# Expert layers of a routed feed-forward: first layer computed transposed, with its weights stationary

## The diff under test

The first layer takes a 128-column block of w1 or w2 as the stationary operand and the transposed rows (128 columns) as the moving one. Its result has hidden units on partitions and rows on columns, four blocks side by side in one PSUM bank, from twelve matmuls instead of three. SiLU and the gate product work on the same shape as before, 128x256. The hidden values are then in the layout that the second layer takes as stationary operand: the two 32-bit transposes and their PSUM banks are left out, and the high and low parts are made from SBUF. The first layer's results rotate through four banks instead of two.

```diff
@@ TensorE, expert_in
-                    b4, b2 = (k8 - 1) % 4, (k8 - 1) % 2
-                    nc.tensor.matmul(bank[b2][:, :], xt_sb[:, b4, 0:P], w12_hi[:, bass.ds(expert, 1), :], start=True, stop=False)
-                    nc.tensor.matmul(bank[b2][:, :], xt_sb[:, b4, P:2 * P], w12_hi[:, bass.ds(expert, 1), :], start=False, stop=False)
-                    nc.tensor.matmul(bank[b2][:, :], xt_sb[:, b4, 0:P], w12_lo[:, bass.ds(expert, 1), :], start=False, stop=True).then_inc(h_ps, 1)
+                    b4 = (k8 - 1) % 4
+                    xh, xl = xt_sb[:, b4, 0:P], xt_sb[:, b4, P:2 * P]
+                    for m in range(2 * H // P):
+                        to = bank[b4][:, m * P:(m + 1) * P]
+                        wh = w12_hi[:, bass.ds(expert, 1), m * P:(m + 1) * P].rearrange("p a n -> p (a n)")
+                        wl = w12_lo[:, bass.ds(expert, 1), m * P:(m + 1) * P].rearrange("p a n -> p (a n)")
+                        nc.tensor.matmul(to, wh, xh, start=True, stop=False)
+                        nc.tensor.matmul(to, wh, xl, start=False, stop=False)
+                        last = nc.tensor.matmul(to, wl, xh, start=False, stop=True)
+                    last.then_inc(h_ps, 1)
@@ TensorE, expert_out
-                if at_least(i, 2) and before(i, SLOTS + 2):
-                    t, b4, b2 = i - 2, (k8 - 2) % 4, k8 % 2
-                    pe.wait_ge(hid_done, t + 1)
-                    for k in range(2):
-                        last = nc.tensor.transpose(bank[2 + b2][:, k * P:(k + 1) * P], hid_sb[:, b4, k * P:(k + 1) * P], id32[:, :])
-                    last.then_inc(ht_ps, 1)
-                    pe.wait_ge(ht_lo_done, t + 1)
+                    pe.wait_ge(hid_lo_done, t + 1)
-                        hh, hl = ht_hi[:, b4, k * P:(k + 1) * P], ht_lo[:, b4, k * P:(k + 1) * P]
+                        hh, hl = hid_hi[:, b4, k * P:(k + 1) * P], hid_lo[:, b4, k * P:(k + 1) * P]
@@ ScalarE, expert
-                    nc.scalar.activation(act_sb[:, k8 % 4, :], bank[k8 % 2][:, 0:H], ACT.Silu).then_inc(act_done, 1)
+                    nc.scalar.activation(act_sb[:, k8 % 4, :], bank[k8 % 4][:, 0:H], ACT.Silu).then_inc(act_done, 1)
-                    act.wait_ge(ht_ps, i)
-                    nc.scalar.copy(ht_hi[:, (k8 - 1) % 4, :], bank[2 + (k8 - 1) % 2][:, 0:H]).then_inc(ht_hi_done, 1)
+                    act.wait_ge(hid_done, i)
+                    nc.scalar.copy(hid_hi[:, (k8 - 1) % 4, :], hid_sb[:, (k8 - 1) % 4, :]).then_inc(hid_hi_done, 1)
@@ VectorE, gate_and_split
-                    nc.vector.tensor_tensor(hid_sb[:, b4, :], act_sb[:, b4, :], bank[b4 % 2][:, H:2 * H], ALU.mult).then_inc(hid_done, 1)
+                    nc.vector.tensor_tensor(hid_sb[:, b4, :], act_sb[:, b4, :], bank[b4][:, H:2 * H], ALU.mult).then_inc(hid_done, 1)
-                    dve.wait_ge(ht_hi_done, i - 1)
-                    nc.vector.tensor_tensor(ht_lo[:, b4, :], bank[2 + b4 % 2][:, 0:H], ht_hi[:, b4, :], ALU.subtract).then_inc(ht_lo_done, 1)
+                    dve.wait_ge(hid_hi_done, i - 1)
+                    nc.vector.tensor_tensor(hid_lo[:, b4, :], hid_sb[:, b4, :], hid_hi[:, b4, :], ALU.subtract).then_inc(hid_lo_done, 1)
```

More of the change, by code:

```diff
@@ L180, in graph_attention_moe @@
         xt_sb = mask_flat[:, 0:4 * CH].rearrange("p (b n) -> p b n", b=4)
-        ht_hi = mask_flat[:, 1024:1024 + 4 * H].rearrange("p (b n) -> p b n", b=4)
-        ht_lo = mask_flat[:, 2048:2048 + 4 * H].rearrange("p (b n) -> p b n", b=4)
+        hid_hi = mask_flat[:, 1024:1024 + 4 * H].rearrange("p (b n) -> p b n", b=4)
+        hid_lo = mask_flat[:, 2048:2048 + 4 * H].rearrange("p (b n) -> p b n", b=4)
         ya_sb = qk_hi[:, :, :, :].rearrange("p g a n -> p (g a n)").bitcast(F32)
@@ L230, in graph_attention_moe @@
         xt_ps, xt_done, h_ps, act_done, hid_done = sem("xt_ps"), sem("xt_done"), sem("h_ps"), sem("act_done"), sem("hid_done")
-        ht_ps, ht_hi_done, ht_lo_done, y_ps, y_done = sem("ht_ps"), sem("ht_hi_done"), sem("ht_lo_done"), sem("y_ps"), sem("y_done")
+        hid_hi_done, hid_lo_done, y_ps, y_done = sem("hid_hi_done"), sem("hid_lo_done"), sem("y_ps"), sem("y_done")
         y_stored = [sem(f"y_stored{b}") for b in range(8)]
```

## The computation

```python
x = x + _L0_gnn_ref(_layernorm(x), adj, Wq, Wk)          # 3327 x 128
...
probs = softmax(x @ gate_w + gate_b)                      # 16 experts
top_probs, top_idx = top_k(probs, 2)                      # renormalised to sum 1
h1 = einsum('bsd,edh->bseh', x, w1)                       # 128 -> 256
h2 = einsum('bsd,edh->bseh', x, w2)
hidden = silu(h1) * h2
expert_out = einsum('bseh,eho->bseo', hidden, w3)         # 256 -> 128
x = x + sum over the two experts of top_prob * expert_out
```

## Where the time went without the edit

| what | value |
|---|---|
| median of 3 runs | 542.73 us (542.01 to 543.2) |
| span of the profiled execution | 544.0 us |
| busy share PE, DVE, ACT, POOL | 78%, 78%, 59%, 53% |
| expert stage, first to last scatter | starts 416.43 to 524.01 us |
| starts of the four loop turns on PE | about 457, 470.2, 483.0, 495.8 us |
| tile pitch inside a turn (L729 starts 475.23, 476.62, 478.02) | 1.40 us |
| second-layer matmuls L753 to L755, pitch in the chain | about 0.06 us |
| granted clock 420 to 445 us, 445 to 512 us | 0.93, 1.00 |
| PE busy of 20.00 us, 470 to 490 us | 18.55 us |

### Profiler output for the unedited kernel

How to read it: one execution, slowest core, us unless ns; L and a number is a source line. 1 busy time by engine, 2 the same in 40 slices (tenths; PEclk the granted TensorE clock), 3 DMA queues, 4 the chain that set the end, 5 groups by cost and what they waited for, 6 DMA issues and landing times.

```text
span 544.0 us, 13935 instructions
## 1 busy us (share of the span) xinstructions
PE 426.6 (78%) x4192; PEld 343.3 (63%) x4193; DVE 422.7 (78%) x1177; ACT 321.5 (59%) x792; POOL 287.5 (53%) x302
## 2 busy tenths in 40 slices
PE   2787898978787887888797869697868788999930
PEld 1565787867676776777686758586735455566620
DVE  5899989879696978888787878787966885666626
ACT  1776566665565646564566565556646566777830
POOL 4548533455545444545363636383646777666640
PEclk9999999899999898989799999898989899999975
DMA  8302585454545362727272637301032243322129
GB/s 253 135 2 66 167 331 178 141 169 140 169 124 184 101 208 69 240 65 241 61 214 95 202 106 192 116 20 39 26 85 65 74 140 93 87 70 73 60 58 318
DMA packets 43951, 70.40 MB, mean 129 GB/s; under 512 B 5066, under 2 KB 27229, under 8 KB 43796
## 3 DMA queue, kind: packets, MB, share of 16 engines
q1 hardware_dynamic: 34740, 54.00, 32.2%
q0 software_dynamic: 5776, 14.38, 8.4%
q10 hardware_dynamic: 3408, 1.70, 1.0%
HBM read 60.29 MB, written 10.82 MB: 131 GB/s over the span
## 4 chain that ended last, share of the span: by engine, by line
PE 28%; DVE 23%; issue 17%; POOL 13%; DMA 10%; ACT 6%; ACTq 1%; DVEq 1%; POOLq 1%; SPq 0%
DVE p_lo L1011 7%; DMA w_raw<-in_L_ffn_w_dram 6%; POOL routed_rows L498 5%; DVE mask L1004 5%; PE o_ps L648 5%; PE bank L729 2%; PE bank L742 2%; ACT p_full L855 2%; PE o_ps L649 2%; PE bank L618 2%; ACT p_hi L856 2%; PE bank L613 2%; PE bank L731 2%; PE bank L730 2%; PE bank L614 2%
## 5 line engine op out<-in xcount | busy, mean ns | idle before, releaser
L648 PE MATMUL o_ps<-f_aug,p_hi 128*128 128x257 f16 x676 | 137.7, 283 | 62.1 <-DVE p_lo L1011 60.7
L1011 DVE TENSOR_TENSOR p_lo<-p_full,p_hi 128x512 f16<-128x512 f32 x169 | 138.9, 822 | 45.1 <-ACT p_hi L856 41.4
L855 ACT ACTIVATE p_full<-bank 128x512 f32<-128x512 f32 x169 | 101.1, 598 | 91.3 <-PE bank L618 91.1
L649 PE MATMUL o_ps<-f_aug,p_lo 128*128 128x129 f16 x676 | 127.4, 225 | 0.0
L648 PEld LDWEIGHTS o_ps<-f_aug,p_hi 128*128 128x128 f16 x676 | 67.6, 100 | 81.2 <-DVE p_lo L1011 71.7
L856 ACT ACTIVATE p_hi<-bank 128x512 f16<-128x512 f32 x169 | 100.5, 594 | 0.0
L613 PE MATMUL bank<-qk_hi 128*128 (+1 forms) x338 | 94.4, 279 | 1.7 <-DVE mask L1004 1.7
L618 PE MATMUL bank<-id,mask 128*128 128x128 f16 x676 | 95.1, 223 | 0.0
L614 PE MATMUL bank<-qk_lo,qk_hi 128*128 (+1 forms) x338 | 94.4, 279 | 0.0
L615 PE MATMUL bank<-qk_hi,qk_lo 128*128 (+1 forms) x338 | 94.4, 279 | 0.0
L1004 DVE TENSOR_SCALAR mask<-adj_sb 128x512 f16<-128x512 int32 x169 | 92.9, 555 | 0.5 <-DMA adj_sb<-in_adj_dram 0.5
(11 more groups left out here) (189 smaller groups left out, 878.2 us busy)
## 6 DMA issues: line engine op xcount, KB each, us to landing
adj_sb<-in_adj_dram SPq DMA_DIRECT2D x24, 768.0 KB, 5.2
adj_sb<-in_adj_dram SPq DMA_DIRECT2D x12, 1024.0 KB, 5.0
adj_sb<-in_adj_dram SPq DMA_DIRECT2D x12, 767.0 KB, 4.2
w_raw<-in_L_ffn_w_dram POOLq DMA_DIRECT2D x12, 512.0 KB, 6.3
adj_sb<-routed_rows SPq DMA_DIRECT2D x67, 65.0 KB
out_dram<-x_sb SPq DMA_DIRECT2D x5, 320.0 KB, 5.5
qk_hi<-expert_rows SPq DMA_DIRECT2D x4, 320.0 KB, 7.9
qk_lo<-expert_rows ACTq DMA_DIRECT2D x4, 320.0 KB, 8.7
```

Source lines behind the costliest of these rows:

```text
L648: nc.tensor.matmul(o_ps[:, a, 0:2 * D + 1], p_hi[:, b, at], f[:, 0:2 * D + 1], start=first, stop=False)
L649: last = nc.tensor.matmul(o_ps[:, a, 0:D + 1], p_lo[:, b, at], f[:, 0:D + 1], start=False, stop=final)
L855: nc.scalar.activation(p_full[:, b, :], bank[b][:, :], ACT.Exp).then_inc(p_done, 1)
L1011: nc.vector.tensor_tensor(p_lo[:, b, :], p_full[:, b, :], p_hi[:, b, :], ALU.subtract).then_inc(p_lo_done, 1)
```

## Forecast, written ahead of the run

The prediction took the wait for copied rows to bound the loop and GpSimd's scatter the unrolled tiles. Loop pitch +0.8, turn starts -1.8 and unrolled tiles -1.3 summed to -2.3 us, giving 540.4 us, range 537.6 to 542.8.

## Timing with the edit

The kernel now needs 3.0% more time.

The changed kernel takes 558.81 us (median of 4 runs, 557.94 to 559.98), the kernel before 542.37 us: a ratio of 1.0295 with a 95% interval of 1.0271 to 1.032. It is 3% slower; 2.3 us less had been forecast.

What follows compares the result with a forecast made beforehand.

Steps and rivals of the forecast that it cites:

- the new first layer: Loop of the expert stage: twelve 128-column matmuls take 0.67 us for 0.65, pitch near 1.40 us, 40 tiles cost 0.8 us more.
- The wait that sets the pitch: Loop: row transposes, VectorE's copy and first layer make the 1.40 us pitch; removing 0.22 us of hidden transposes leaves the wait.
- The start of a turn: Start of four turns: only 0.33 us of second layer remains between transposes and first layer, saving about 0.45 us each, 1.8 in all.
- The unrolled first 27 tiles: Expert stage's first tiles: TensorE's work falls from 1.33 to 1.11 us, GpSimd's scatter then limits at 1.28; 1.3 us saved.
- strongest rival: Loop: 0.3 us idle per tile lowers the clock, six or seven half-clock tiles cost 0.8 us each, 544.5 us; no separate chance.

## Looking back

### Why the prediction was wrong

**The main cause.** The change replaces three 512-column matmuls a tile by twelve of 128 columns, whose weights lie at addresses that depend on the tile's expert. The program computes such an address anew for each 128-column block, high and low: eight computations a tile instead of two. With two of them in a block TensorE's instruction stream needs 0.237 us a block, the three matmuls 0.168. With everything else as changed but constant first-layer addresses the kernel took 539.2 us where the one before took 540.88, ratio 0.9974 (0.9937 to 1.001); the change itself has 1.0295 (1.0271 to 1.032). And the kernel before with nothing but its 512-column matmuls cut into the same four blocks took 556.42 us, 1.0304 times before. With the high weights alone at a constant address, one computation in each block, a single run took 540.82 us against 538.64 for the kernel before. The cause is neither the stationary role of the weights nor the short matmuls as such, but short matmuls together with two address computations for every three of them.

**Which step failed.** The prediction priced the new first layer at 12 x 0.056 = 0.67 us a tile from the starts of the second layer's matmuls and wrote 0.8 us into the sum. It took 0.90 to 0.95 us, and the pitch in a turn rose from 1.40 to 1.64 us: over 40 tiles that is 40 x 0.24 = 9.6 us in place of the 0.8. The term left out the address computations between the matmuls. The price per matmul was right inside a block (0.06 us). But the second layer's own rows already showed 0.11 us between its two blocks of three, where TensorE has no lead behind a turn's start. From the timeline of the kernel before:

```profile
483.40 0.22 PE L755 MATMUL o_ps<-w_lo,mask 128*128 x1
483.51 0.23 PE L753 MATMUL o_ps<-w_hi,mask 128*128 x1
```

In the steady part it is 0.055 us there. TensorE's queue then has three 512-column matmuls, 0.65 us, during which addresses are computed ahead. The change takes just that cover away, so a pace read from the kernel before didn't carry over.

**The wait that sets the pitch: right for the kernel before, but not for the changed one.** The prediction said that row transposes, their copy and the first layer make the tile pitch of 1.40 us, so that the hidden transposes, in the shadow of the wait for that copy, are worth nothing a tile. With the transposes alone left out the pitch stayed at 1.40 us and the kernel took 538.85 us, ratio 0.9982 (0.9954 to 1.0011). In the changed kernel the wait is no longer alone: with it hidden, by moving the row transposes ahead of the first layer, the pitch was 1.66 to 1.69 us and the time 557.27 us (one run).

**The start of a turn: wrong sign.** A gain of 0.45 us in each of four turns was expected. TensorE's idle time there grew from 1.26 to 1.76 us. The reason is the same: without a lead of the instruction stream over the matmuls the load of the expert numbers starts 0.40 us behind the last row transpose, where it started 0.09 us ahead of it, and is exposed in full. With constant first-layer addresses the gap was back at 1.29 us and the turn 12.10 us instead of 12.84. The gain itself was also put too high: with the hidden transposes alone left out a turn became 0.27 us shorter, since the second layer took 0.57 us behind a turn's start and not the 0.33 us of the sum.

**The unrolled first 27 tiles: wrong sign.** They were to gain 1.3 us, since TensorE's work would fall from 1.33 to 1.11 us a tile, below the 1.28 us of a scatter. From the first to the 28th scatter 50.02 us passed instead of 47.28. The gain failed apart from the loss: with the hidden transposes alone left out this part took 47.26 us. Its scatters were 47.28 / 27 = 1.75 us apart on average, so neither 1.33 nor 1.28 us was its pace. As to the loss of 2.7 us, with constant first-layer addresses the part took 48.12 us; since the granted clock over it differed as well (0.96 before, 0.93 after, 0.89 with constant addresses), how much of the loss the instruction stream makes here is not shown.

**The clock: foreseen, but for another reason, and only an addition.** The prediction named as its strongest rival that the clock falls because TensorE idles 0.3 us in every tile. That idle time alone didn't do it: with the hidden transposes alone left out two whole turns ran at 1.00. In the changed kernel the clock did fall, behind the gap at a turn's start: three of its four turns ran at 0.88 to 0.89, the second of them with about 3 us at 1.2 GHz, and that turn took 15.86 us against 15.17 us at full clock. That is 0.7 us of a turn's loss of 3.0 us; the turn at full clock already lost 2.33. The 544.5 us named for the rival don't follow from its own terms: 542.7 + 0.8 - 1.8 - 1.3 us with six or seven tiles at 0.8 us give 545.2 to 546.0. Either figure is far too low, since both hold the first layer's term at 0.8 us. The range to 542.8 us left out the possibility that the instruction supply, not the array, sets the pace.

The Trainium skill, page TensorE: Matmul & The Clock Gate, section Back-to-back issue gap, gives 56 ns for a 128-column matmul by itself at full clock and about 81 ns in a real stream of weight load and matmul pairs. The changed kernel's 0.24 us a block is 80 ns a matmul, so by that rule the size of the loss could have been forecast as an estimate. But the runs give another reason than the weight loads: with a weight load for every matmul and constant addresses the pitch is 56 ns (0.17 us a block of three).

### What to carry to other kernels

Before cutting a matmul with a run-time address into shorter ones, count the register instructions that each piece adds, not only columns; long matmuls are what hides them, and a pace of short matmuls next to long ones doesn't hold once the long ones are gone. A change that swaps operand roles can be tested in halves: cutting the old matmuls alone, and making the addresses constant, are two small edits here and separate the instruction stream from the array. Work that stands in the shadow of a wait, as the hidden transposes did, is worth next to nothing when removed.

### What the runs showed of the hardware

- The same three matmuls with their addresses took 0.17 us a block for five blocks after TensorE had run at about 1.2 GHz, and 0.24 us from the seventh on: the instruction stream's lead of 1.07 us, built up in the slow stretch, was down to 0.10 us within some 1.5 us.
- What address computations add isn't proportional to their number. With two in a block of three 128-column matmuls the register instructions recur every 0.237 us and a block takes 0.24 us; with one they recur every 0.124 us, less than the 0.17 us of the matmuls, and a block takes 0.17 us as with none.
- Loading eleven expert numbers into TensorE's registers at a turn's start took 1.31 to 1.47 us.
- The granted clock fell to about 0.5 for some 3 us beginning 1.5 us after a gap of 1.76 us at a turn's start (473.43 to 475.0), though TensorE was busy for 1.54 of those 1.57 us; before, gaps of 1.25 to 1.53 us at all four turn starts left it at 1.00. The length of the gap doesn't decide alone: one of 1.79 us in the changed kernel (489.29) left the clock at 1.00 too. What does was not tried.
